# A macaron transformer block on one core: repeated TensorE products at phase joints, and a reordered output phase

### What is the reference?

```python
x = L0_attn_X                                   # (1, 4096, 256) float32
x = x + 0.5 * ffn(layernorm(x), w_gate, w_up, w_down)
x = x + attention(layernorm(x), Wq, Wk, Wv, Wo, We)
x = x + 0.5 * ffn(layernorm(x), w_gate, w_up, w_down)

def fp4_linear(x, w):                           # blocks of 16, scale = max/6, rounded to the FP4 grid
    return einsum("bsk,nk->bsn", quant(x), quant(w))
def ffn(x, ...):                                # 256 -> 704 -> 256
    return fp4_linear(silu(fp4_linear(x, w_gate)) * fp4_linear(x, w_up), w_down)
def attention(X, ...):                          # 16 heads of 16 channels, 4096 tokens
    ctx = X @ We.T                              # (s, 32)
    scores = Q @ K.T * 0.25 + 0.1 * (ctx @ ctx.T)
    return (softmax(scores) @ V) @ Wo.T
```

### What was edited?

A helper that was there before, keep_running, issues the same product several times into a PSUM area whose content nobody reads. It is now also called at the head of both FFN phases (68 products of 256 columns), in the first three rounds (18 each), in their tails (15 of 384 columns), at the head, after the first transposes and at the end of the projection phase (15, 8 and 32 of 512 columns), and at the end of attention (10 of 512 columns). In the output phase, the first block's high and low parts come from the end of attention, made by ScalarE and GpSimd in `query_c`; VectorE splits block 1 after adding the halves of the last sums, GpSimd begins with block 2 and only when those sums are complete, the multiplication of the last result comes one block later, and two weight loads for the second FFN are issued last instead of near the start.

```diff
+        HEAD_PRODUCTS, EARLY_PRODUCTS, TAIL_PRODUCTS = 68, 18, 15
...
+                keep_running(pe, y_banks[0], w["gu_hi"][:, 0, 0:P], w["gu_hi"][:, 0, 0:D], HEAD_PRODUCTS)
                 turn_x(0, 0)
                 gate_up(0)
...
                     if exists(t - 3):
                         down(t - 3)
+                    else:
+                        keep_running(pe, y_banks[0], w["gu_hi"][:, 0, 0:P], w["gu_hi"][:, 0, 0:D], EARLY_PRODUCTS)
...
                     turn_h(last - 1, 1 - last % 2)
+                    keep_running(pe, g_ps[:, 1024:2 * I], w["gu_hi"][:, 0, 0:P], w["gu_hi"][:, 0, 1024:2 * I], TAIL_PRODUCTS)
                     down(last - 2)
...
+                keep_running(pe, out_ps[:, V_BANKS[0], :], area[:, 0:P], area[:, 0:512], 15)
                 turn(0)
+                keep_running(pe, out_ps[:, V_BANKS[0], :], area[:, 0:P], area[:, 0:512], 8)
                 for b in range(NQB):
                     body(b, b % KEPT)
+                keep_running(pe, out_ps[:, V_BANKS[0], :], area[:, 0:P], area[:, 0:512], 32)
...
+                pool.wait_ge(part_ready, KD)
+                pool.tensor_tensor(parts[1], sums.at[:, :, tokens(0)], parts[0].bitcast(F32), ALU.subtract).then_inc(part_ready, 1)
                 sums.multiply(pool, STEPS - 2)
...
                 times_v(STEPS - 1, 1, NG - 1)
+                keep_running(pe, coarse[0][:, :], key_a[1][half_rows(0, 0, A_ROWS), 0:P], key_a[1][half_rows(0, 0, A_ROWS), 0:512], 10)
...
+                def high_part(k):
+                    act.wait_ge(sums.stored, 16 * (STEPS - NQB + 1))
+                    act.activation(parts[0][:, k, :], sums.at[:, k, tokens(0)], ACT.Copy).then_inc(part_ready, 1)
...
+                            if s == STEPS - 1 and g == 1 and e % GROUP == GROUP - 1:
+                                high_part(e // GROUP)
...
-                for dst, src, loaded in more:
-                    sp.dma_start(dst, src).then_inc(loaded, 16)
                 sums.copy_sum(sp, LAST)
...
                 sums.store(sp, H - 1, tokens(NQB - 1), sums.late_stored)
+                for dst, src, loaded in more:
+                    sp.dma_start(dst, src).then_inc(loaded, 16)
...
                 pool.wait_ge(alo_ready, 1)
-                for b in range(1, NQB):
+                pool.wait_ge(sums.total_ready, LAST + 2)
+                for b in range(2, NQB):
                     low(pool, b)
...
-                low(dve, 0)
                 sums.add_halves(dve, LAST)
+                low(dve, 1)
                 sums.add_quarters(dve, LAST)
...
-                    if b == 1:
+                    if b == 2:
                         sums.multiply(dve, LAST)
```

More of the change, by code:

```diff
@@ L796, in load_queries, with projection_phase @@
         eng.dma_start(self.query_a[half_rows(r, DE, DK), cols].bitcast(F32), self.scratch["q"][0:DK, 1, cols]).then_inc(self.queries_loaded[t], 16)
-def projection_phase(nc, sem, x_all, norm, ident, w, v_all, scratch, x_spilled, first):
+def projection_phase(nc, sem, x_all, norm, ident, w, area, v_all, scratch, x_spilled, first):
     stats, mean, var, tmp, rstd, root = norm
@@ L1091, in multiply, with attention_phase @@
         eng.tensor_tensor(self.wide[:, :], self.total[0:DK, :], self.wide[:, :], ALU.mult).then_inc(self.result_ready, 1)
-def attention_phase(nc, sem, ident, v_all, scratch, sums, first_keys, probs, reload, first, area, w):
+def attention_phase(nc, sem, ident, v_all, scratch, sums, first_keys, probs, reload, first, area, query_c, parts, w):
     with ExitStack() as ctx:
@@ L1098, in attention_phase @@
         key_a, key_b = [[keys, sb(f"key_{name}1", [P, T // 2], F32R)] for keys, name in zip(first_keys, "ab")]
-        query_a, query_c = first.query_a, sb("query_c", [P, T], F32R)
+        query_a = first.query_a
         key_c, query_b = area[:, 2 * QB:2 * QB + T // 2], [area[:, AREA - QB:AREA], area[:, 0:QB]]
@@ L1148, in attention_phase @@
         qc_loaded, first_qc = [sem(f"qc_loaded{n}") for n in range(2)], sem("first_qc")
-        late_v, late_copied = sem("late_v"), sem("late_copied")
+        late_v, late_copied, part_ready = sem("late_v"), sem("late_copied"), sem("part_ready")
         v_ready, table_loaded = sem("v_ready"), sem("table_loaded")
@@ L1498, in _, with output_phase @@
                 steps(body)
-def output_phase(nc, sem, x_all, norm, w, reload, x_reload, sums, more):
+def output_phase(nc, sem, x_all, norm, w, parts, reload, x_reload, sums, more):
     stats, at = norm[0], sums.at
@@ L1517, in low @@
         def low(eng, b):
-            eng.wait_ge(ahi_ready, b + 1)
-            if b >= AT:
+            eng.wait_ge(ahi_ready, b)
+            if b > AT:
                 eng.wait_ge(y_ready, b - AT + 1)
@@ L1536, in _ @@
                 sums.store(sp, H - 1, tokens(NQB - 1), sums.late_stored)
+                for dst, src, loaded in more:
+                    sp.dma_start(dst, src).then_inc(loaded, 16)
             @block.scalar
             def _(act):
-                for b in range(NQB):
-                    if b == 0:
-                        act.wait_ge(sums.stored, 16 * (LAST - 1))
+                act.wait_ge(sums.stored, 16 * (LAST - 1))
+                for b in range(1, NQB):
                     if b >= NQB - 2:
                         act.wait_ge(sums.late_stored, 16 * (b + 3 - NQB))
-                    if b >= AT:
+                    if b > AT:
                         act.wait_ge(y_ready, b - AT + 1)
@@ L1559, in _ @@
                 for b in range(NQB):
-                    pe.wait_ge(alo_ready, b + 1)
+                    if b > 0:
+                        pe.wait_ge(alo_ready, b)
                     if b >= Y:
                         pe.wait_ge(x_done, b - Y + 1)
+                    hi, lo = (at_hi[b % AT], at_lo[b % AT]) if b > 0 else parts
                     for j in range(QT):
@@ L1565, in _ @@
                         for k in range(KD):
-                            last = three_products(pe, y_ps[b % Y][:, j, :], at_hi[b % AT][:, k, tok], at_lo[b % AT][:, k, tok], w["o_hi"][:, k, :], w["o_lo"][:, k, :],
+                            last = three_products(pe, y_ps[b % Y][:, j, :], hi[:, k, tok], lo[:, k, tok], w["o_hi"][:, k, :], w["o_lo"][:, k, :],
                                                   k == 0, k == KD - 1)
@@ L1630, in macaron_kernel @@
         first = First(sem, early_sb["key_a0"], early_sb["query_a"], (early_sb["turned_x"], early_sb["key_b0"]), scratch)
-        projection_phase(nc, sem, x_all, norm, ident, w, v_all, scratch, x_spilled, first)
+        projection_phase(nc, sem, x_all, norm, ident, w, area, v_all, scratch, x_spilled, first)
         at = early_sb["turned_x"][:, :].bitcast(F32).rearrange("p (k t) -> p k t", k=KD)
@@ L1647, in macaron_kernel @@
         reload = [[part] for part in early[0:2]] + [[part] for part in back[0:2]] + [[early[2], back[2]], [early[3], back[3]]]
-        attention_phase(nc, sem, ident, v_all, scratch, sums, first_keys, probs, reload, first, area, w)
+        both = ctx.enter_context(ExitStack())
+        query_c = both.enter_context(nc.sbuf_tensor("query_c", [P, T], F32R))
+        parts = [query_c[:, n * KD * QB:(n + 1) * KD * QB].rearrange("p (k t) -> p k t", k=KD) for n in range(2)]
+        attention_phase(nc, sem, ident, v_all, scratch, sums, first_keys, probs, reload, first, area, query_c, parts, w)
         again.update({n: home[:, 0:KD * 2 * I].rearrange("p (a b) -> p a b", a=KD) for n, home in (("gu_hi", early_sb["query_a"]), ("gu_lo", area))})
-        output_phase(nc, sem, x_again, norm, again, (o_reload, 16 * len(OUT_W)), (x_reload, 16 * X_PARTS), sums, [(again[n].bitcast(F32), dram[n], ffn_reload) for n in ("gu_hi", "gu_lo")])
+        output_phase(nc, sem, x_again, norm, again, parts, (o_reload, 16 * len(OUT_W)), (x_reload, 16 * X_PARTS), sums, [(again[n].bitcast(F32), dram[n], ffn_reload) for n in ("gu_hi", "gu_lo")])
+        both.close()
         ffn_phase(nc, sem, "_2", x_again, norm, ident, (ffn_reload, 16 * len(FFN_W)), again, out, None, None)
```

### What did one profiled run look like?

How to read it: one execution, slowest core, us unless ns; L and a number is a source line. 1 busy time by engine, 2 the same in 40 slices (tenths; PEclk the granted TensorE clock), 3 DMA queues, 4 the chain that set the end, 5 groups by cost and what they waited for, 6 DMA issues and landing times. The chain is left out here.

```text
span 3763.2 us, 73546 instructions
## 1 busy us (share of the span) xinstructions
PE 3653.3 (97%) x28144; PEld 2485.6 (66%) x28144; DVE 3116.2 (83%) x5242; ACT 2531.5 (67%) x4814; POOL 1103.4 (29%) x904
## 2 busy tenths in 40 slices
PE   3998999999999999999999999999999999999799
PEld 3997666666666666666666666666666666665698
DVE  7996888888888888888888888888888888885798
ACT  4664567766776667766677667766677667766465
POOL 5990122222222222222222222222222222222597
PEclk9999999999999999999999999999999999999899
DMA  3004310101010101010101010100000000012000
GB/s 132 18 20 170 97 36 14 20 14 20 13 21 13 21 12 21 13 21 13 21 13 21 12 20 13 21 13 19 15 18 16 18 15 19 16 24 79 19 19 23
DMA packets 245853, 105.74 MB, mean 28 GB/s; under 512 B 172800, under 2 KB 216224, under 8 KB 244512
## 3 DMA queue, kind: packets, MB, share of 16 engines
q1 hardware_dynamic: 240880, 97.34, 10.7%
q10 hardware_dynamic: 4656, 4.10, 0.4%
HBM read 63.80 MB, written 32.51 MB: 26 GB/s over the span
## 5 line engine op out<-in xcount | busy, mean ns | idle before, releaser
L1462 DVE TENSOR_REDUCE tops<-coarse 128x1 f32<-128x512 f32 x4048 | 2472.0, 683 | 484.1 <-PE coarse L1320 484.1
L1451 ACT ACTIVATE x_all<-fine 128x512 f32<-128x512 f32 x4096 | 2061.5, 625 | 788.2 <-PE fine L1341 788.1
L1341 PE MATMUL fine<-query_a,key_a 48*128 48x512 f32 x4096 | 1574.3, 428 | 0.3
L1341 PE MATMUL fine<-query_c,area 64*128 64x512 f32 x4096 | 1487.3, 393 | 0.0
L1341 PE MATMUL fine<-area,key_b 33*128 33x512 f32 x4096 | 1486.8, 392 | 0.0
L1320 PE MATMUL coarse<-key_a,query_a 48*128 48x512 f32 x4078 | 1422.5, 417 | 8.0 <-PEq L841 7.3
L1320 PEld LDWEIGHTS coarse<-key_a,query_a 48*128 48x128 f32 x4078 | 716.2, 185 | 496.1 <-issue 220.0
L1350 PE MATMUL o_ps<-x_all,vh 128*32 128x512 f32 x8192 | 984.8, 598 | 0.0
L1341 PEld LDWEIGHTS fine<-area,key_b 33*128 33x128 f32 x4096 | 763.6, 187 | 74.2
L1341 PEld LDWEIGHTS fine<-query_a,key_a 48*128 48x128 f32 x4096 | 751.9, 184 | 70.1 <-ACT x_all L1451 10.2
L1341 PEld LDWEIGHTS fine<-query_c,area 64*128 64x128 f32 x4096 | 756.6, 185 | 39.9
(11 more groups left out here) (207 smaller groups left out, 2879.8 us busy)
## 6 DMA issues: line engine op xcount, KB each, us to landing
area<-scratch_q SPq DMA_DIRECT2D x256, 64.0 KB, 2.0
area<-neg_max SPq DMA_DIRECT2D x1024, 0.5 KB, 2.0
query_a<-scratch_q SPq DMA_DIRECT2D x256, 32.0 KB, 1.8
key_b<-scratch_k SPq DMA_DIRECT2D x32, 256.0 KB, 3.5
x_all<-in_L_attn_X SPq DMA_DIRECT2D x4, 1024.0 KB, 12.4
spilled_x<-x_all SPq DMA_DIRECT2D x32, 128.0 KB, 1.7
scratch_q<-p_s_lo SPq DMA_DIRECT2D x16, 256.0 KB, 2.3
scratch_k<-p_s_lo SPq DMA_DIRECT2D x16, 256.0 KB, 2.9
```

Of the source, the lines that this page charges most:

```text
L1341: return pe.matmul(fine[i % 2][:, r, :], keys, query, start=at == 0, stop=at == CHUNKS - 1)
L1451: act.activation(probs[:, i % RING, r, :], fine[i % 2][:, r, :], ACT.Exp).then_inc(probs_ready, 1)
L1462: dve.tensor_reduce(tops[n][:, idx // KB, idx % KB:idx % KB + 1], bank, AX.X, ALU.max).then_inc(tops_ready, 1)
```

### How fast was the old version?

| What | Value |
|---|---|
| median of three runs | 3764.41 us (3764.03 to 3766.96) |
| the profiled execution | 3765.0 us, span 3763.2 us |
| TensorE (PE) busy | 3653.3 us, 97% of the span |
| VectorE (DVE) busy | 3116.2 us, 83% |
| ScalarE (ACT) busy | 2531.5 us, 67% |
| GpSimd (POOL) busy | 1103.4 us, 29% |
| mean granted TensorE clock | 0.991 |
| first FFN to projection | about 300 us into the span |
| attention to output phase | about 3475 us |
| output phase to second FFN | about 3510 us |

### What was expected?

TensorE was taken to bound most of the kernel, with the change acting where it starves at phase joints; 4.3 + 5.5 + 1.5 + 2 + 1 = 14.3 us gain, so 3750 us, range 3743 to 3759.

### What happened to the run time?

The edit hardly moved the run time (-0.22%).

The changed kernel took 3753.94 us, the median of 14 runs, where the kernel before took 3762.23 us over 14 runs: a ratio of 0.9978, 95% interval 0.9972 to 0.9985, or about 8 us less. The forecast was 3750 us, 3743 to 3759.

What follows compares the result with a forecast made beforehand.

Steps and rivals of the forecast that it cites:

- Faster by over 0.2%: Whole kernel: the chance given to a gain of more than 0.2% was 0.82; within 0.2% 0.14, slower 0.04.
- Output phase, 4.3 us: Output phase: with block 0 split beforehand and GpSimd held back, VectorE's first residual add comes near 3481.3, not 3485.80; gain 4.3 us.
- The ten products hold the barrier by 1.3 us: End of attention: the added products delay the barrier by about 1.3 us, already counted in the output phase's gain.
- Projection head 1.5 us: Head of projection: fifteen low-clock products take 6.4 us, delaying first transposes about 1.4 us; 5 us at 0.50 vanish, net 1.5.
- start of attention 1 us: Start of attention: a gain of 1 us, as VectorE's reductions limit it.
- Tails of the two FFNs, 2 us: Ends of both FFN phases: the clock stood at 0.89 in the last 13 us; together a gain of about 2 us.
- Second FFN 5.5 us: Second FFN, gate/up of its first four tiles: of some 8 us lost to slow products, about 5.5 come back.
- first FFN nothing: First FFN: the clock is already full there, so no gain.
- The limit named for tile 3: Second FFN, tile 3: the joint chain over GpSimd becomes the limit, so only about 5.5 of some 8 us come back.
- The strongest way to be slower: Every head: the clock stays low through added products, which queue ahead of real work; kernel about 3773 us; slower had chance 0.04.

### Why was the prediction right, and where its terms were not?

The measured change is about 8 us (3762.23 to 3753.94 us; ratio 0.9978, interval 0.9972 to 0.9985), and three things carry it. The main cause is the new order of the output phase: alone, without any repeated product, it brought 6.8 us by its ratio (3757.69 against 3764.87 us) and shortened the stretch from attention's last copy to the last statistics from 35.2 to 28.5 us; all repeated products together, in the old order, brought 3.8 us by theirs. The second is TensorE's clock, kept at 2.4 GHz over the head of the projection and of attention: from the first projection product to the maxima of attention's second step 117.4 to 118.3 us in the six traces with the products there, and 122.0 us in the two without. The products at the head and in the early rounds of the FFNs bring 4.4 us more (3749.63 us with them and without tail products, 3754.04 us with none). Products in two other places give back 1.9 us at the end of attention and 2.6 us in the tail of each FFN (by traces; by medians the two tails cost 4.3).

- *Faster, 3750 us, range 3743 to 3759.* Right in direction and in range, but the gain was forecast at 14.3 us and is 8.3. The sum is too high by 6.0 us, and one term, the tails, is off by 6.3 by the medians. That this seems to leave little else to explain is partly luck: the projection and the start of attention brought 2.8 us more than forecast, the heads and first rounds of the FFNs 1.1 us less, and the range is 16 us wide. "Faster by over 0.2%" came out at 0.22%, with 0.2% inside the interval.
- *Output phase, 4.3 us.* The size held (4.9 us in the trace), the mechanism only in part. The forecast had VectorE's first add arrive earlier since GpSimd is held back. With GpSimd let go again the kernel took 3754.23 us, no more than the whole change. What counts is that TensorE starts on a block made ready beforehand (0.9 us after the last copy where nothing holds the barrier, instead of 3.35); that its clock stayed up in both traces without the ten products (23.7 us for all output products, not 26.0); and that VectorE has no backlog at the end (3.9 us behind the last product, not 5.9). In the old order two additions and a copy of the last sums, 2.5 to 2.8 us each beside GpSimd, stood in front of the first add; in the new one they take 0.42 to 0.68 us, and with GpSimd let go only one of them is slow again.
- *The ten products hold the barrier by 1.3 us.* They cost 1.9 us in the trace, and were not needed: without them, after a pause of 0.97 us, the clock stayed at 1.00 in both traces; with them, after a pause of 0.30 us, it fell in three of four. In the old order, with them, it fell too, after a wait of 2.74 us.
- *Projection head 1.5 us, start of attention 1 us.* Too small by 2.8: the stretch from the first projection product on gained 4.5 us, and that product itself came 0.9 us sooner after the first FFN (9.7 instead of 10.6 us, in all six traces with the products). The fifteen products were priced at the low clock (6.4 us, and a late first transpose), but the clock had not fallen yet when they began: they took 3.65 us and delayed nothing. At the start of attention the forecast took VectorE's reductions as the limit; there TensorE had stood at 0.57 for 8 us and for 4 us more in the trace of before, and with the high clock 2.6 us came back between the first product of attention and the maxima of its second step, for 0.8 us that the 32 products held its start.
- *Tails of the two FFNs, 2 us.* This is the step that failed, in its sign. The granted clock of 0.89 in the last 13 us was taken for the thing to win, and the place of the products was not looked at: they stand behind the pause, in front of down products whose inputs are ready, and delay them by 2.6 us in each FFN. With them the low clock still came in two of eight tails, and in the whole change's own trace it set in 3 us before they ran. Without them the kernel took 3749.63 us, 4.3 less than with them. A tail at the full clock was worth 1.5 us, so the size forecast for both was of the right order; these products do not buy it.
- *Second FFN 5.5 us, first FFN nothing.* The products at both heads and in both first rounds together brought 4.4 us by the times, so the sum of the two terms was near, partly by luck. Between the first gate/up product of the second FFN and the last silu, before and after differ by 3.5 us, but two traces without products in the FFN differ from after by 1.2 us only. A gain read off one trace contained that trace's luck with the clock. The limit named for tile 3, the chain over GpSimd, was not seen either: at the full clock the silus of tiles 1 to 3 follow at 6.2 us each, with and without the early products, and without them the chain runs from the gate/up products over the silu and VectorE's split back to TensorE. And "in the first FFN the clock is already full" misread the trace: the clock column of before reads 1.00 at that head, but the gate/up products stand 0.43 us apart there, as in the two other traces without head products, and 0.23 us in all five with them. Filling that pause shortened the first tile from 5.4 to 6.5 us down to 4.1, for a start up to 1 us later. About 3 us of the 4.4 lie in the tails, where the clock was low in five of six without head and early products and in two of ten with them; why is open.
- *The strongest way to be slower, the clock staying low through the products.* It did not happen at the heads: the 68 products took 10.2 us in the second FFN, just the pause, and the first gate/up product came 12.3 us after the last statistics instead of 12.2 (12.6 to 12.8 in three other traces with them). The 3773 us named for this way come out only if 4.5 us of gains that need the high clock are kept (projection, tails, start of attention); without them it is about 3777.

The Trainium skill (TensorE: Matmul & The Clock Gate, "What's actually happening") says that the clock is gated by recent activity and that the number of slow products varies from run to run. The traces agree: at the head of the first FFN, with the same code up to there, the first seven, six and eleven gate/up products came 0.43 us or more apart. The Trainium skill (SBUF — State Buffer, "Who interferes with whom") says that a VectorE instruction with two inputs in SBUF contends with a GpSimd instruction that reads SBUF. The trace agrees: the sum of 17 by 512 took 0.68 us alone and 2.78 us beside GpSimd.

### What carries over to other kernels?

Look at where a repeated product stands, not at how low the clock is: it pays inside a pause that nothing else fills, and costs its length in front of work that is ready or in front of a barrier. Making the first operand ready before the phase ends removes most of the pause itself; in both traces here the clock then stayed up with nothing to hold it. When the price of a low clock is read from one trace, compare it with a second trace of the same code first, since its low stretches move, and check the clock column against the distance of equal products.

### What did the runs show of the hardware?

The place of the low stretches is not a property of the code. The first FFN without repeated products ended at 295.9 us in one trace and at 299.3 and 299.9 us in two others, with a low clock in its tail in the latter two only. Pauses of TensorE of 2.8 to 2.9 us in the tails were followed by a low clock in seven of sixteen cases. The pauses of 12.5 to 13.5 us between the weights and the first FFN were followed by slow products in all three traces without head products (512 columns every 0.43 us instead of 0.23). The profile's clock column showed that in one of them (0.56 over 47 to 60 us with the new order alone); in the other two, the trace of before among them, it read 1.00 over such products. Where the low stretches fall is worth up to 4 us per phase here, as much as most terms of the forecast.
